# A two-layer token kernel: another order of the attention instructions on TensorE

### Which function is being tuned?

```python
def rope(x):
    ...
    x1, x2 = (x[..., 0::2], x[..., 1::2])
    r1 = x1 * cos - x2 * sin
    r2 = x1 * sin + x2 * cos
    return jnp.stack([r1, r2], axis=-1).reshape(B, S, D)
q = rope(X @ Wq + bq)
k = rope(X @ Wk + bk)
v = X @ Wv + bv
...
scores = jnp.einsum('bqhd,bkhd->bhqk', qh, kh) / jnp.sqrt(jnp.float32(hd))
causal = jnp.tril(jnp.ones((S, S), dtype=bool))
scores = jnp.where(causal[None, None, :, :], scores, -jnp.inf)
weights = jax.nn.softmax(scores, axis=-1)
out = jnp.einsum('bhqk,bkhd->bqhd', weights, vh).reshape(B, S, D)
return out @ Wo + bo
```

### What was edited?

Four things change in the order of the work. The turn of a chunk stands one step later than the piece that completes its maxima (`ripe`), and ahead of the values matmuls of that step instead of behind them. A projection also stands ahead of the values matmuls (of their second half). The values matmuls of a step are issued in two halves of their query columns: the first between the two pairs of scores of a step, the second near the end of the step; each half has four heads, so there are twice as many matmuls of half the width. In the last round the lead of the pieces falls on a straight line by one step in four, without the floor of 7.

```diff
--- before.py
+++ after.py
@@ -291,13 +291,13 @@
 
     ahead = 12 if t < 1 else min(20, 16 + (t - 9) / 3) if t >= 9 else 12 + t / 2
     tail = NSTEP - sum(CT * (c + 1) for c in range(NCH))
-    return ahead if t <= tail else max(7, min(ahead, 20 - (t - tail + 3) / 2.8))
+    return ahead if t < tail else 20 - (t - tail) / 4
 
 
 def schedule():
 
 
-    order, done, turned, normed = [], 0, [], []
+    order, done, turned, ripe, normed = [], 0, [], [], []
 
     def project(r, c):
         order.append(("project", r, c))
@@ -332,10 +332,10 @@
         max_piece()
     shift()
 
-    def values(k):
+    def values(k, half):
         r, c, j = STEPS[k]
-        order.append(("values", k))
-        if j == CT * (c + 1) - 1:
+        order.append(("values", k, half))
+        if half and j == CT * (c + 1) - 1:
             order.append(("evict", r, c))
             normed.append((r, c))
 
@@ -348,23 +348,31 @@
             while done < start + (goal - start) * (n + 1) // 4:
                 max_piece()
             order.append(("scores", k, h))
+            if n == 1 and k >= LAG:
+                values(k - LAG, 0)
         if j >= CT * c:
             order.append(("select", k))
         if normed:
             order.append(("norm",) + normed.pop(0))
-        if k >= LAG:
-            values(k - LAG)
-        shift()
+        if ripe:
+            order.append(("shift",) + ripe.pop(0))
+        ripe += turned
+        turned.clear()
         if r + 1 < NR:
             for n, at in enumerate(PROJECT_AT[r + 1]):
                 if into == at:
                     project(r + 1, n)
+        if k >= LAG:
+            values(k - LAG, 1)
+        if r + 1 < NR:
+            for n, at in enumerate(PROJECT_AT[r + 1]):
                 if into in (at + 1, at + 2):
                     rotate(r + 1, n, *((0, 1) if into == at + 1 else (2, 3)))
             if into in (6, 14, 18, 28):
                 order.append(("values_in", r + 1, (6, 14, 18, 28).index(into)))
     for k in range(NSTEP - LAG, NSTEP):
-        values(k)
+        values(k, 0)
+        values(k, 1)
         while normed:
             order.append(("norm",) + normed.pop(0))
     assert done == len(PIECES)
@@ -577,20 +585,23 @@
                         if not par:
                             mm.then_inc(s_full, 1)
                     elif what == "values":
-                        step = item[1]
+                        step, half = item[1:]
                         r, c, j = STEPS[step]
                         q0 = first_query(c, j)
+                        mid = (q0 + CH) // 2
+                        lo, hi = (mid, CH) if half else (q0, mid)
                         pe.wait_ge(p_full, 2 * step + 2)
                         if j >= CT * c:
                             pe.wait_ge(selected, SELECT_AT["select", step] + 1)
-                        if j == 0:
+                        if j == 0 and not half:
                             if CHUNK_AT["evict", r, c]:
                                 pe.wait_ge(ot_full, CHUNK_AT["evict", r, c])
                             pe.wait_ge(vg_ready, NCH * r + c + 1)
                         for h in range(GH):
-                            mm = pe.matmul(obank[32 * h:32 * h + 32, q0:CH], VG[:, r % 2, j, h, :], probs[:, step % NBUF, h, q0:CH],
-                                           start=j == 0, stop=j == CT * (c + 1) - 1)
-                        mm.then_inc(pv_done, 1)
+                            mm = pe.matmul(obank[32 * h:32 * h + 32, lo:hi], VG[:, r % 2, j, h, :], probs[:, step % NBUF, h, lo:hi],
+                                           start=j == 0 and not half, stop=j == CT * (c + 1) - 1, skip_group_check=True)
+                        if half:
+                            mm.then_inc(pv_done, 1)
                     elif what == "norm":
                         pe.wait_ge(ot_full, CHUNK_AT[("evict",) + item[1:]] + 1)
                         for t in range(CT):
```

### What did one profiled run look like?

The page is one execution under the profiler, slowest core; times in us unless marked ns, Lnnn a source line. Parts: engine busy times, 40 slices in busy tenths (PEclk is TensorE's granted clock), DMA queues, the critical chain, the costliest instruction groups (busy, mean ns, idle before and its releaser), DMA issues. The chain is left out here.

```text
span 1476.1 us, 19555 instructions
## 1 busy us (share of the span) xinstructions
PE 1001.6 (68%) x6892; PEld 518.7 (35%) x6892; DVE 925.0 (63%) x2150; ACT 547.6 (37%) x829; POOL 325.9 (22%) x395
## 2 busy tenths in 40 slices
PE   0564379888888878988888888688702999970000
PEld 0453122232222222222222222277601999960000
DVE  4765477878778778786877865232365111129987
ACT  0221013456556557465545676522200333320000
POOL 4331322321331231231142000100052111115200
PEclk9999656999999799798988997755655999995555
DMA  6111230210121121021021000000034899952102
GB/s 187 26 32 36 68 91 16 81 46 20 57 64 41 40 81 40 17 82 43 21 94 37 2 1 2 6 0 0 0 116 165 306 330 325 328 186 60 29 0 87
DMA packets 62787, 116.65 MB, mean 79 GB/s; under 512 B 19466, under 2 KB 47228, under 8 KB 57324
## 3 DMA queue, kind: packets, MB, share of 16 engines
q1 hardware_dynamic: 56220, 102.24, 21.1%
q0 software_dynamic: 6480, 13.28, 3.3%
HBM read 88.67 MB, written 26.80 MB: 78 GB/s over the span
## 5 line engine op out<-in xcount | busy, mean ns | idle before, releaser
L639 DVE TENSOR_REDUCE piece_max<-PSB 128x1 f32<-128x512 f32 (+2 forms) x960 | 521.3, 603 | 113.9 <-PE PSB L555 62.9
L610 ACT ACTIVATE probs<-PSB 128x1024 f32<-128x1024 f32 x480 | 413.8, 895 | 383.2 <-PE PSB L575 380.0
L555 PE MATMUL PSB<-KT,QT 48*128 48x512 f16 (+2 forms) x960 | 314.1, 391 | 90.5 <-DVE piece_max L639 41.1
L575 PE MATMUL PSB<-QT,KT 50*128 50x512 f16 x960 | 294.0, 387 | 20.0 <-DMA QT<-shifts 15.6
L591 PE MATMUL PSB<-probs,VG 128*32 128x512 f32 (+3 forms) x1920 | 252.2, 602 | 0.0
L555 PEld LDWEIGHTS PSB<-KT,QT 48*128 48x128 f16 x960 | 78.2, 97 | 358.1 <-DVE piece_max L639 258.5
L530 POOL TENSOR_SCALAR_AFFINE_SELECT probs<-probs 128x512 f32<-128x512 f32 x96 | 61.0, 635 | 397.4 <-ACT probs L610 397.4
L1067 ACT ACTIVATE hidden<-PSB,expert_w 128x128 f32<-128x128 f32 x234 | 64.8, 375 | 122.1 <-PE PSB L1038 122.1
L575 PEld LDWEIGHTS PSB<-QT,KT 50*128 50x128 f16 x960 | 78.9, 97 | 66.0 <-ACT probs L610 35.6
L558 PE MATMUL PSB<-masks,mask_rows 64*128 64x128 bf16 x384 | 86.7, 240 | 0.0
L1047 PE MATMUL PSB<-expert_w,hidden 128*128 128x192 f32 x468 | 82.6, 326 | 0.0
(11 more groups left out here) (226 smaller groups left out, 1301.6 us busy)
## 6 DMA issues: line engine op xcount, KB each, us to landing
expert_w<-in_experts SPq DMA_DIRECT2D x39, 1251.0 KB, 7.9
rope<-in_rope SPq DMA_DIRECT2D x24, 512.0 KB, 3.6
parts<-rotated_split SPq DMA_DIRECT2D x48, 256.0 KB, 2.3
QT<-parts SPq DMA_DIRECT2D x144, 32.0 KB, 1.8
KT<-parts SPq DMA_DIRECT2D x144, 32.0 KB, 1.8
sorted_x<-zero_rows SPq DMA_DIRECT2D x13, 288.0 KB, 8.8
xs<-sorted_x SPq DMA_DIRECT2D x39, 96.0 KB, 5.5
sorted_y<-ys POOLq DMA_DIRECT2D x39, 96.0 KB, 6.1
```

Source lines behind the costliest of these rows:

```text
L555: mm = pe.matmul(bank[:, 0:w], QT[at, r % 2, pr, q0:q0 + P], KT[at, r % 2, pr, k0:k0 + w], start=True, stop=kc != c)
L575: mm = pe.matmul(sbank(pr)[:, par, q0:CH], KT[at, r % 2, pr, j * P:(j + 1) * P], QT[at, r % 2, pr, c * CH + q0:(c + 1) * CH], start=True, ...
L610: act.activation(probs[:, step % NBUF, 2 * pr:2 * pr + 2, q0:CH], sbank(pr)[:, :, q0:CH], ACT.Exp, scale=1.0 / HD ** 0.5).then_inc(p_full, 1)
L639: dve.tensor_reduce(tops[:, h * CT + qt, kc:kc + 1], ring(item)[:, 0:piece_width(c, qt, kc)], AX.X, ALU.max).then_inc(ring_free, 1)
```

### How long did it take before?

| | before |
|---|---|
| median of three runs | 1486.92 us (1484.55 to 1491.06) |
| the profiled execution, its own time | 1477.82 us |
| its span | 1476.1 us |
| PE busy | 1001.6 us (68%) |
| DVE busy | 925.0 us (63%) |
| ACT busy | 547.6 us (37%) |
| POOL busy | 325.9 us (22%) |

### Did it help?

New time over old: 0.9664, so faster.

The kernel went from 1485.74 us (median of four runs, 1481.8 to 1491.06) to 1435.81 us (four runs, 1431.56 to 1441.42). The ratio is 0.9664, with a 95% interval of 0.9617 to 0.9711: 3.4% faster. On another chip, beside other variants, the same kernel gave 1439.03 us against 1479.3 us, ratio 0.9797 (0.969 to 0.9905). Ratios here compare fast executions alone (one that took over 1.5% more than the fastest of its kernel is left out), so they are not always the quotient of the medians.

A forecast was written before the change was run, and what follows sets the result against it. It took no engine as saturated in the attention, TensorE and VectorE waiting on each other over three ring banks. Its terms, 15 + 12 + 9 + 20 - 32 = 24 us off 1487 us, gave 1463 us, range 1435 to 1496 us.

The forecast's parts named there:

- the price of what the reorder and the lead remove: Attention: part of each TensorE wait that moved turns, projections and last-round lead end: 15, 12 and 9 us, 36 in all.
- The straight lead: Last chunks' maxima finish some six steps sooner, so most of the 12.5 us DMA wait for turned maxima goes: 9 us.
- The turn a step later and ahead of the values: In the attention, TensorE's 21.8 us wait for the shift goes; 15 us counted, since part becomes slack elsewhere.
- The projection ahead of the values: Projections reach VectorE about 1 us earlier, 20 times; half the values fill TensorE's 17.1 us wait behind them: 12 us.
- Both together: Turns and projections ahead of the values in the attention: 15 us and 12 us counted, 27 us.
- The cost of the halves: Two 256-column values blocks take 1.28 us against 1.06: 0.22 us a step, 53 us over 240 steps, 32 on the path.
- What the halves bring: Shorter values blocks take a third of VectorE's 61.3 us of waits for pieces: 20 us saved.
- net price of 12 us for the halves: Splitting the values in the attention: 32 us of added block time on the path, less 20 us of VectorE waits saved.
- The sum: Whole kernel: 15 + 12 + 9 + 20 - 32 = 24 us off 1487 us, giving 1463 us.

### Why the prediction had the direction right and the size too small

The forecast was 1463 us, 24 us faster; the kernel took 1435.81 us, 49.9 us faster, at the lower edge of the range (1435 to 1496 us).

The main cause of the gain is the place of the turns and projections. With these two alone moved ahead of the values matmuls (the turn also a step later), and nothing else, the kernel had 0.9696 of its time (0.9635 to 0.9757), 3.0% less. The straight lead alone gave another 1.4% (0.7 to 2.0%). The values in two halves gave nothing alone (0.9999) and cost 24 us within the change (1439.03 us with them, 1415.11 us without, on one chip).

The step that failed is the price of what the reorder and the lead remove. The forecast took a part of each wait of TensorE that they end, 15 us for the turns, 12 for the projections and 9 for the lead, 36 us in all. With exactly these three and whole values the kernel had 0.9615 of its time (0.9514 to 0.9716), which is 42 to 72 us less, and in the profile the attention became 48.0 us shorter. The clearest part is the lead, where the wait was not the whole price.

- **The straight lead: right in kind, half its size.** It was counted at 9 us, most of TensorE's wait for the turned maxima to come by DMA (12.5 us). With the lead alone the last round of the attention, the only one that it touches, fell from 96.5 to 77.9 us; and with turns and projections moved in both, it fell from 94.2 us to 78.8 us with the lead. The two waits that it removes there were 3.69 and 3.17 us. In the kernel before, the granted clock fell during each of them and stayed at half for 10.2 us, and its mean in that round was 0.84; with the lead alone it was 1.00. So the waits went, and the stretches of slow steps that followed them went too. As an estimate from these rows, the missing 0.16 of the clock are worth at most 15 us of the 96.5, which with the 6.9 us of waits covers the 18.6 us. The forecast had no term for the clock here.
- **The turn a step later and ahead of the values: its waits went.** It was counted at 15 us, out of the 21.8 us that TensorE waited for the shift. With the turns alone the wait fell to 1.8 us and the attention ended 14.8 us sooner in the profile; the timed runs gave 1.5%, with an interval (0.9718 to 0.9981) too wide to confirm a size.
- **The projection ahead of the values: right in kind, too small.** It was counted at 12 us, from TensorE's wait behind the projection (17.1 us, which fell to 3.0). The term left out that VectorE's own wait for the projection (42.9 us) shrinks too, to 27.5 us. With the projections alone the attention ended 18.0 us sooner in the profile; the timed runs (0.9784 to 1.0015) do not show it clear of noise.
- **Both together: more than counted.** The forecast had 27 us; the timed ratio of the two together stands for 36 to 54 us. Their profile had 29.2 us of it in the attention, but it was taken of the slowest of the four executions. In rounds 1 to 4 (counted from 0, of six) they took 24.8 us off 495.2: 11.5 us in the 118 steps (from the first exponential of a step to that of the next) that had the full clock in both profiles, 0.10 us a step, and 13.2 us in the 42 others. The mean clock there was 0.92 against 0.89. Whether the order raised the clock is not shown, since profiles with the order of before had 0.88 to 0.91.
- **The cost of the halves: counted by the wrong duration.** "A values block of 256 columns takes 0.64 us, so two halves take 1.28 us, 0.22 us more per step" treats a block's shown duration as the time that it holds TensorE. With both halves back to back the sixteen matmuls took 1.07 us against 1.06 us for the eight whole ones, and the kernel was no slower (0.9962). Apart from one another, each half holds TensorE for 0.57 us (a block starts at 405.49 us, the next piece at 406.06 us), the whole block for 1.00 us (402.49 to 403.49 us). That is 0.14 us a step, 34 us over 240 steps where the forecast had 53, and TensorE's busy time in the attention rose by 29 us (638.0 to 667.4 us) with the halves alone.
- **What the halves bring: mis-seen.** A third was to go from VectorE's 61.3 us of waits for pieces; it was 60.8 us with the halves alone (62.9 us before, in the same window). They do make a step at full clock shorter, by 0.12 us in 134 such steps of rounds 1 to 4. That gain is given back at the waits for DMA and behind them. In the last round, where VectorE is busy for only half the time (47.8 of 96.5 us before), TensorE is the nearer limit, and the halves cost 6.3 us (85.1 against 78.8 us), close to 40 steps of 0.14 us. The forecast's net price of 12 us for the halves (53 us cut to 32 on the path, less 20 of gain) came near the 10.0 us of the two profiles, but by luck: the waits that were to give the 20 us did not shrink, and the 53 us were 34.
- **A new wait that the forecast did not have.** The forecast expected the wait for the turned maxima to go. In the kernel after, TensorE waits 7.16, 8.27 and 7.49 us for the turned maxima of the last chunk of rounds 1 to 3, and 5.73 us for the keys of the last round. Before, none of these was over 2 us. SyncE issues the maxima's transfers in the order of the program, behind the twelve copies of a projection, so TensorE comes earlier to data that does not. On one chip these four waits were 17.6 us without the halves and 30.4 us with them.
- **The sum.** In the profiles the attention gained 48.0 us with all but the halves, where the forecast had 36; the halves then cost 10.0 us, where it had 12. Between the first two profiles the attention gained only 31.4 us, 12.4 of them in the last round. Another 9.3 us of the 40.7 us between them lie behind the attention, in code that did not change. That remainder ranged from 514.9 to 529.6 us over ten profiles with no relation to the edits, and the kernel before had drawn 527.5 us. The repeat on the other chip gave a ratio of only 0.9797, about 30 us, and the intervals of the two comparisons barely meet (0.969 to 0.9905, 0.9617 to 0.9711), so the 49.9 us are likelier too much than too little.

Still open: the medians say that the halves cost 24 us within the change and the two profiles show 10 us. The profiles were of the slowest execution without the halves and the fastest with them, which accounts for part of it. How much of the whole gain is the clock's is open too: the clock fell during each long wait for DMA, but no run held it fixed.

### What carries over to other kernels?

Where two engines hand a small ring of buffers to each other, look at what stands in one block between two hand-overs, and put work that the other engine waits for at the head of the block and work for nobody in particular behind it: that reorder alone gave 3.0% here without changing one instruction. Do not price a wait by its length alone: look at the granted clock behind it. The clock fell during two waits of 3.7 and 3.2 us and stayed at half for 10.2 us each time, and with both gone the last round was 18.6 us shorter. Time the price of a split by the gap from the block's start to the next instruction's start, not by its shown duration, and keep matmuls of one tile shape together. When a change speeds up the loop, look for the transfer that was just in time before, since it is the next limit.

### What did the runs show of the hardware that was not expected?

Two transfers of 256 KB took more than twice as long when a 512 KB load had been issued just ahead on the same queue. From the queue's timeline in the kernel before:

```profile
532.52 0.37 SPq L446 DMA_DIRECT2D rope<-in_rope  x1
534.90 0.38 SPq L454 DMA_DIRECT2D parts<-rotated_split  x1
535.33 0.46 SPq L455 DMA_DIRECT2D parts<-rotated_split  x1
537.70 3.34 SPq L463 DMA_DIRECT2D QT<-parts  x6
```

and in the full change, timed again:

```profile
520.25 0.37 SPq L454 DMA_DIRECT2D rope<-in_rope  x1
521.17 0.38 SPq L462 DMA_DIRECT2D parts<-rotated_split  x1
521.61 0.46 SPq L463 DMA_DIRECT2D parts<-rotated_split  x1
527.67 2.65 SPq L471 DMA_DIRECT2D QT<-parts  x6
```

With 2.4 us between the load and the copies, the copies had landed, and the next issue began, 2.4 us after the second copy was issued; with 0.9 us it was 6.1 us. Over five profiles (the kernel before, the one after, turns and projections alone, all but the halves, the full change again) this time was 2.3 to 2.7 us wherever the load had been issued over 10 us ahead, and 3.6 to 6.5 us in the nine places where it had been issued 0.5 to 1.25 us ahead. In the faster kernel the queue comes to the copies with less time behind the load, and the turned maxima behind them come later still. That this is why TensorE's wait grew is argued from these rows; moving the load was not tried.

The granted clock is tied to such waits. After 380 us, in the profiles of the kernel before, the kernel after, turns and projections alone, and all but the halves, it fell to half during every wait of TensorE for DMA of over 3 us in the attention (16 waits of 3.17 to 8.27 us), and came back 6.8 to 17.1 us later. At half clock a block of eight values matmuls of 512 columns took 1.94 us, at full clock 1.06 us.
